# GpSimd's feed-forward products in two pieces, two scale loads moved to the end of a queue, and new counts of warming products

**Profiler page.** One profiled execution on the slowest core, in us unless ns is written; L12 is line 12 of the kernel. 1 busy time (PEld: TensorE's weight loads), 2 busy tenths in 40 slices (PEclk: granted clock), 3 DMA queues, 4 the chain that ended last, 5 costly groups with the idle time before them and its releaser, 6 DMA issues.

```text
span 178.0 us, 5801 instructions
## 1 busy us (share of the span) xinstructions
PE 161.6 (91%) x2459; PEld 118.3 (66%) x2459; DVE 133.5 (75%) x317; ACT 100.4 (56%) x225; POOL 74.6 (42%) x95
## 2 busy tenths in 40 slices
PE   7999699979969997999999999989998998957983
PEld 7987566655858754655747776546765778925972
DVE  0005979978998888678679876869788779899982
ACT  2023658877657787343542847857767747163540
POOL 2003214832715287586925845161025075444400
PEclk9999999999997999999999999999999999999999
DMA  5979960060000000000000000000000000100002
GB/s 206 352 254 424 422 254 4 7 239 0 4 4 4 0 4 2 0 4 0 4 0 6 0 4 0 4 0 2 4 4 0 0 0 4 35 0 4 33 0 74
DMA packets 3273, 10.49 MB, mean 59 GB/s; under 512 B 624, under 2 KB 1584, under 8 KB 2608
## 3 DMA queue, kind: packets, MB, share of 16 engines
q1 hardware_dynamic: 2528, 9.06, 13.3%
q10 hardware_dynamic: 720, 1.07, 1.6%
HBM read 9.54 MB, written 0.59 MB: 57 GB/s over the span
## 4 chain that ended last, share of the span: by engine, by line
PE 51%; DVE 23%; DMA 8%; ACT 8%; issue 5%; POOL 3%; SPq 2%; DVEq 0%; ACTq 0%
PE ring L989 10%; DMA w_o_rhs_s<-in_w_o_rhs 8%; PE ring L1009 8%; PE ring L980 6%; PE S L1215 3%; PE ring L1245 3%; DVE area_b L920 3%; PE ring L1199 2%; ACT area_b L516 2%; PE ring L1261 2%; PE ring L1250 2%; DVE blk_h L728 2%; PE ring L973 2%; PE ring L998 2%; PE ring L1191 2%
## 5 line engine op out<-in xcount | busy, mean ns | idle before, releaser
L998 PE MATMUL ring<-warm_b 128*128 128x72 bf16 x612 | 24.9, 205 | 1.9 <-POOL warm_b L423 1.0
L998 PEld LDWEIGHTS ring<-warm_b 128*128 128x128 bf16 x612 | 23.4, 105 | 3.8 <-ACT gate_T L516 1.7
L752 DVE BATCH_NORM_STATS2 st<-h 128x6 f32<-128x256 f32 x20 | 8.5, 424 | 13.7 <-ACT h L534 12.7
L516 ACT ACTIVATE area_d<-ring 100x288 f32<-100x288 f32 (+2 forms) x32 | 11.9, 413 | 11.6 <-PE ring L1250 8.3
L989 PE MATMUL ring<-w_o_s,area_c 128*128 128x256 f32 (+1 forms) x96 | 16.7, 347 | 0.0
L1009 PE MATMUL ring<-w_b_s,xnT 128*128 128x512 f32 (+1 forms) x40 | 16.6, 601 | 0.0
L478 POOL TENSOR_TENSOR rope<-rope 128x512 f32<-128x512 f32 x9 | 11.4, 1271 | 9.3 <-DVE rope L775 9.2
L989 PEld LDWEIGHTS ring<-w_o_s,area_c 128*128 128x128 f32 (+1 forms) x96 | 13.6, 172 | 1.6
L463 POOL TENSOR_TENSOR wraw<-wraw,blk_w 128x1024 f32<-128x1024 f32 x6 | 11.5, 1934 | 7.1 <-DVE blk_w L816 7.1
L473 POOL TENSOR_TENSOR wq<-w_magic,blk_w 128x1024 bf16<-128x1024 bf16 x6 | 11.6, 1926 | 5.1 <-DVE w_magic L738 5.1
L436 POOL TENSOR_SCALAR ve<-mv 128x1 f32<-128x1 f32 x15 | 3.4, 228 | 23.7 <-DVE mv L757 23.1
(11 more groups left out here) (181 smaller groups left out, 387.4 us busy)
## 6 DMA issues: line engine op xcount, KB each, us to landing
area_a<-in_emb SPq DMA_DIRECT2D x3, 416.0 KB, 6.7
w_b_s<-in_w_b SPq DMA_DIRECT2D x1, 1152.0 KB, 17.9
wraw<-in_gate_w SPq DMA_DIRECT2D x1, 1024.0 KB, 13.0
wraw<-in_up_w SPq DMA_DIRECT2D x1, 1024.0 KB, 15.8
w_o_s<-in_w_o SPq DMA_DIRECT2D x1, 1024.0 KB, 20.1
wraw<-in_down_w SPq DMA_DIRECT2D x1, 1024.0 KB, 4.8
area_a<-in_emb ACTq DMA_DIRECT2D x2, 416.0 KB, 6.1
w_a_s<-in_w_a SPq DMA_DIRECT2D x1, 576.0 KB, 11.0
```

What stands on the lines that cost most here:

```text
L516: last = act.activation(o, a, f, scale=s)
L998: pe.matmul(ring[begun[0] % RING][:, 0:72], warm_b[:, :], warm_b[:, 0:72], start=True, stop=True)
```

**Starting point.**

| what | before |
|---|---|
| time, median of 3 (all) | 179.94 us (178.93 to 182.88) |
| the profiled execution's time; its span | 179.8 us; 178.0 us |
| PE busy | 161.6 us, 91% |
| DVE busy | 133.5 us, 75% |
| ACT busy | 100.4 us, 56% |
| POOL busy | 74.6 us, 42% |
| chain that ended last | PE 51%, DVE 23%, DMA 8%, ACT 8%, issue 5%, POOL 3% |
| warming products | 612, 24.9 us |
| granted TensorE clock, mean | 0.99 |
| five small DVE instructions of `wscale.0` on the scales | the first starts at 25.20 us, the instruction after them at 26.12 us |
| DVE's wait for TensorE at 40.25 us | 1.12 us |
| scale loads, issue to landing | 8.5 us and 11.2 us |

**Reference program.**

```python
def fake_quant_nvfp4(x, global_scale):
    xb = x.reshape(sh[:-1] + (sh[-1] // BLOCK, BLOCK))      # BLOCK = 16
    amax = jnp.max(jnp.abs(xb), axis=-1, keepdims=True)
    sc = jnp.clip(amax / FP4_MAX * global_scale, 0.0, FP8_MAX)
    sc8 = sc.astype(jnp.float8_e4m3fn).astype(jnp.float32)
    dq = sc8 / global_scale
    ...
    return (q * dq).reshape(sh)

def nvfp4_linear(x, w, s_in):
    s_w = fp4_global_scale(w)
    xq = fake_quant_nvfp4(x, s_in)
    wq = fake_quant_nvfp4(w, s_w)
    return jnp.einsum('bsh,oh->bso', xq, wq)

gate_out = nvfp4_linear(x, gate_w, s_in[0])
up_out = nvfp4_linear(x, up_w, s_in[0])
hidden = _silu(gate_out) * up_out
return nvfp4_linear(hidden, down_w, s_in_down[0])
```

**Patch.** GpSimd's steps `hidden` and `fp4` multiply in pieces of 32 blocks (512 columns) and signal after the last. The two scale loads leave ScalarE's queue for the end of SP's first loads, and the five instructions that read them go from `wscale.0` to `wscale.1`. Six counts of warming products change. The conditions with `i < 4` and `i - 3` mean the same as those they replace (there are five tiles).

```diff
 WARM = {
-    ("start", 0): 80, ("ckv", 0): 19, ("pT0", 0): 14, ("v0", 2): 12, ("pT0", 2): 17, ("pT0", 3): 19,
+    ("start", 0): 78, ("ckv", 0): 19, ("pT0", 0): 13, ("v0", 2): 13, ("pT0", 2): 44, ("pT0", 3): 19,
     ("xn1", 0): 7, ("ffn0", 0): 8, ("xn1", 2): 10, ("ffn0", 2): 11, ("gate", 1): 11, ("ctx1", 3): 10,
-    ("down", 0): 18, ("xn3", 3): 195, ("gate", 3): 8, ("down", 1): 18, ("hidT", 3): 155,
+    ("down", 0): 18, ("xn3", 3): 205, ("gate", 3): 8, ("down", 1): 18, ("hidT", 3): 150,
 }
...
             sp.dma_start(w_o1_s[:, :, :].rearrange("p c n -> p (c n)"), w_o1).then_inc(d_o1, 16)
+            sp.dma_start(gs[:, 3:4], s_in_down.unsqueeze(0).broadcast_to([P, 1])).then_inc(d_sin, 16)
+            sp.dma_start(gs[:, 4:5], s_in.unsqueeze(0).broadcast_to([P, 1])).then_inc(d_sin, 16)
...
                     pool.wait_ge(hscale, i + 1)
-                    pool.tensor_tensor(v, v, blk_h[:, i % 2, 4, 0:nb].unsqueeze(2).broadcast_to([P, nb, BLK]),
-                                       ALU.mult).then_inc(hscaled, 1)
+                    for a in range(0, nb, 32):
+                        last = pool.tensor_tensor(v[:, a:a + 32, :], v[:, a:a + 32, :],
+                                                  blk_h[:, i % 2, 4, a:a + 32].unsqueeze(2).broadcast_to([P, 32, BLK]), ALU.mult)
+                    last.then_inc(hscaled, 1)
                 elif step == "fp4":
...
                     pool.wait_ge(hround, i + 1)
-                    pool.tensor_tensor(v, v, blk_h[:, i % 2, 1, 0:nb].unsqueeze(2).broadcast_to([P, nb, BLK]),
-                                       ALU.mult).then_inc(hidq, 1)
+                    for a in range(0, nb, 32):
+                        last = pool.tensor_tensor(v[:, a:a + 32, :], v[:, a:a + 32, :],
+                                                  blk_h[:, i % 2, 1, a:a + 32].unsqueeze(2).broadcast_to([P, 32, BLK]), ALU.mult)
+                    last.then_inc(hidq, 1)
...
-            act.dma_start(gs[:, 3:4], s_in_down.unsqueeze(0).broadcast_to([P, 1])).then_inc(d_sin, 16)
-            act.dma_start(gs[:, 4:5], s_in.unsqueeze(0).broadcast_to([P, 1])).then_inc(d_sin, 16)
...
                 elif step == "wscale":
 
-                    if i == 0:
+                    if i == 1:
                         dve.wait_ge(d_sin, 32)
                         yield from scale_parts(3)
                         yield from scale_parts(4)
                         yield (dve.tensor_scalar(gs_x[:, :], gs[:, 4:5], DOWN_Y, None, ALU.mult))
-                    else:
+                    if i >= 1:
                         dve.wait_ge(wquant, 2 * i)
```

More of the change, by code:

```diff
@@ L664, in _ @@
                         wait_job(act, "wT4", (5, 3)[i])
-                    if i < NT - 1:
+                    if i < 4:
                         act.wait_ge(hscaled, i + 1)
                     else:
-                        act.wait_ge(hscaled_late, 1)
+                        act.wait_ge(hscaled_late, i - 3)
                     act.activation(wq4[i % 2][:, 0:n].bitcast(U16), top_half(hid[:, i % 2, 0:n]).bitcast(U16), ACT.Copy,
```

**Outcome.** Faster: a run takes 0.61% less time than it did.

The changed kernel takes 178.43 us (median of 20 executions, 177.79 to 183.10) against 179.84 us for the kernel before in the same comparison (20 executions, 178.41 to 184.79). The ratio is 0.9939 with a 95% interval of 0.9917 to 0.9960, so 1.1 us less, well clear of noise and far inside 2%.

The account below looks back on a forecast made before the run. The prediction saw a relay of VectorE, TensorE and ScalarE in the first half, one led by VectorE in the last 30 us. Terms -0.9 + 0.9 - 0.5 - 0.5 = -1.0 us gave 178.9 us from 179.94, range 177.7 to 180.7.

Parts of the forecast that it names:

- The loads: VectorE's 1.56 us wait for a weight load: 256 four-byte packets ahead of it go to the end, minus 0.5 us (0 to 1).
- The five small instructions: Five one-column VectorE scale instructions move from before the first softmax into the stretch feeding those softmaxes: plus 0.9 us.
- a longer wait for the warming to bridge: The moved scale instructions also lengthen TensorE's wait for VectorE's second softmax, which the warming products must cover; no separate size.
- The warming: At TensorE's 1.76 us wait for the second softmax, 44 products keep the clock up, halving four fp32 products: minus 0.9 us.
- The other five counts of warming products: The warming counts changed elsewhere lie in waits, so they were given no term in the sum.
- The pieces: In the tail, GpSimd's 1.94 us product cut in two lets a held VectorE scale instruction in earlier: minus 0.5 us.
- The doubt that stood beside the forecast: In the tail, VectorE, let in at about 152.45, may be held again by GpSimd's second piece; no separate size.

**Why the prediction was right, and in which terms it was off.**

**The main cause.** Two loads of one number each, spread to 128 partitions in four-byte packets, went out ahead of the weight loads and held them up (`w_a` landed 11.0 us after its issue and lands at 9.5 now, `w_b` 17.9 and 16.2); moved behind, they let the weight load that VectorE waits for come 1.65 us earlier. With the whole change in place and only these two loads put back, the weight load was read at 17.95 us in place of 16.31 and the kernel took 180.44 us, 0.8% more than the kernel before, where the whole change takes 0.6% less. The second cause is the 44 warming products, which keep in the clock what the loads gained: with the loads and the scale instructions moved and 17 products left, ten of eleven undisturbed executions fell below full clock and their mean time was 179.60 us against 179.41 for the kernel before; with 44 products none of ten fell, and the ratio was 0.9956.

The forecast was 178.9 us, 1.0 us less than before. The changed kernel took 178.43 us, and the measured difference was 1.1 us. Three of the four terms of the sum were off, and their errors went against each other, so that the sum came out is in part luck:

- **The loads: forecast minus 0.5 us, measured minus 1.65 us** at the first instruction that waits for them, minus 1.8 us in the span. This is the term that was mis-sized most, and its stated bounds of 0 to 1 us did not hold it. Windows of the kernel before would have sized it (the last number is GB/s, the one before it the busy share of the DMA engines):

```profile
8.90:13.35 4.45, 4.45 (x22) 3.93 (x21) 0.00 (x0) 1.14 (x5) 0.00 (x0) 1.00 0.72 254
13.35:17.80 4.45, 4.39 (x38) 3.39 (x36) 2.42 (x10) 1.68 (x7) 1.75 (x3) 1.00 1.01 424
...
17.80:19.40 1.60, 0.00 (x0) 0.00 (x0) 1.37 (x5) 0.56 (x2) 0.00 (x0) 1.00 1.01 427
```

From 8.9 to 13.35 us it moved 254 GB/s, and 424 GB/s right after. At 424 the bytes of that window take 4.45 x 254 / 424 = 2.7 us, so an estimate from these rows is that about 1.8 us of the queues' time was lost there. The Trainium skill's page "DMA: Bandwidth & Descriptors", section "Issuing engines are not separate DMA queues", says that transfers started by different engines end up on the same 16 DMA engines and interleave. By that rule a load on ScalarE's queue can delay one on SP's, and two windows of one stretch, 245 GB/s with the loads put back and 420 GB/s with them last, agree. Why so few bytes cost that much no run here shows.
- **The five small instructions: forecast plus 0.9 us, measured plus 0.87 us, but by another way.** The forecast had them cost 0.9 us in VectorE's second scale step and gain nothing where they left, as a wait for TensorE there would swallow it. Both parts were off. The second step went from 4.99 to 6.28 us, plus 1.29, with the loads moved and with them put back alike: five instructions at 0.19 us are 0.93, and one idle of 0.38 us now stands before the first old instruction of the step. Why it is idle there wasn't tested. And 0.42 us of what the instructions left behind did come through: with the loads put back, the weight load is read when it was before (17.95 against 17.96 us), the reciprocal ahead of the step starts at 39.83 us in place of 40.25, and the last scale product of the step at 46.11 in place of 45.24. With the loads and these instructions alone moved it is the same: the weight load 1.13 us early, the reciprocal 1.56, the last scale product 0.28. The consequence that the forecast named, a longer wait for the warming to bridge, was right.
- **The warming: forecast minus 0.9 us if the clock stays up, measured about minus 0.55 us on average.** The mechanism is as forecast: the granted clock is 1.00 from 51 to 56 us, and the four products take 1.03 us in place of 1.92. The ten transposes ahead of them ran in part at half clock too, 1.74 us against 1.28, which the forecast left out. What the forecast took from one trace and did not ask is how often that fall comes. In the kernel before 15 of 38 undisturbed executions have a mean clock of 0.99, and they are 1.4 us longer (178.3 against 176.9), which is about 0.55 us on average. And it has two waits where the clock can fall. The 44 products alone guard only the second, and gave 0.9993 (0.9934 to 1.0051), with the clock at 0.50 near 21 us in the trace and two of six executions at 0.99: no gain was seen, though the interval is too wide to rule out the forecast one. The first wait, in which TensorE ran no matmul from 17.80 to 19.40 us, is closed by the loads:

```profile
17.40:19.40 2.00, 2.00 (x28) 1.59 (x27) 1.86 (x9) 1.86 (x7) 0.55 (x1) 1.00 0.99 415
```

  That is the changed kernel's window of the same place, with TensorE busy throughout. The other five counts of warming products, which the forecast put at nothing, were not run by themselves.
- **The pieces: forecast minus 0.5 us, measured minus 0.14 us** in the trace, from the reduction after which VectorE was held to the transposes that wait for it, and about 0.15 us lost again behind them: from those transposes to the start of VectorE's last instruction it is 17.87 us where it was 17.72, and GpSimd's last product takes 2.08 us there where it took 1.94. With the pieces alone changed the ratio was 0.9985 (0.9941 to 1.0030), which tells neither nothing nor 0.5 us apart. The doubt that stood beside the forecast, that VectorE may be held again by the second piece, was the outcome. The Trainium skill's page "SBUF — State Buffer", section "Who interferes with whom", says that a VectorE instruction with two inputs in SBUF contends with a GpSimd instruction that reads SBUF, while a reduction never does. The trace agrees: the reduction took 0.68 us under the first piece, as before, and an instruction with two inputs 0.99 us under the second, where it took 0.25 before.

The account in spans: at full clock the median went from 176.9 to 176.4 us, and the share of executions with a fallen clock went from 15 of 38 to 0 of 23, another 0.55 us on average. Together that is minus 1.05 us, against 1.1 measured. The 0.5 us at full clock is minus 1.8 for the loads, by the run that put them back (178.2 us), and plus 1.3 for the rest, of which the traces give the five instructions 0.87. The remaining 0.4 us is not assigned; medians of the same kernel differ by 0.3 us between two comparisons.

**What to carry to other kernels.**

Look at the GB/s of the window in which small loads are in flight: two scalars, each spread over 128 partitions, weigh next to nothing in bytes and held up the weight loads here by about 1.6 us, though they were in another engine's queue. Ask of a fall of the clock that one trace shows how many executions have it and how many waits can cause it; guarding one of two waits gave nothing that could be measured. When work moves from one step to another, follow both places: here 0.42 us of the gain at the old place came through, and the new place paid 0.36 us more than the instructions themselves take. When a product is cut so that another engine can get in between, see what the instruction after the freed one is, as the next piece can hold that one.

**What the runs showed that was not expected.**

- With the loads and the five instructions moved and 17 warming products left, VectorE's longer step (1.3 us more) opened a second wait of 1.02 us on TensorE, ahead of those products, and the clock then was down for about 6 us in the profiled execution and at 0.981 on average in four of eleven, where no undisturbed execution of the kernel before was below 0.989.
- The same kernel has executions with and without the fall. The Trainium skill's page "TensorE: Matmul & The Clock Gate", section "What's actually happening", says that the number of matmuls that run at the low level when a kernel starts differs from run to run of one kernel, and that there are two levels only. The windows here show 1.00 and 0.50 (2.4 and 1.2 GHz), and 23 executions of the kernel before at full clock beside 15 at 0.99: the two levels agree, and the difference from run to run is seen here in the middle of a kernel.
- Two GpSimd products of 512 columns took 2.08 us together where one of 1024 took 1.94, so a cut costs 0.14 us on GpSimd.
